# The second transfer of every shift row issued by ScalarE, with new orders, a new list of loads and five matmuls on ones

**Trace summary.** The page is one execution under the profiler, slowest core; times in us unless marked ns, Lnnn a source line. Parts: engine busy times, 40 slices in busy tenths (PEclk is TensorE's granted clock), DMA queues, the critical chain, the costliest instruction groups (busy, mean ns, idle before and its releaser), DMA issues.

```text
span 187.6 us, 4131 instructions; the slowest of 8 cores (184.5 to 187.6 us)
## 1 busy us (share of the span) xinstructions
PE 175.5 (94%) x1524; PEld 152.8 (81%) x1524; DVE 134.4 (72%) x380; ACT 117.5 (63%) x254; POOL 84.2 (45%) x99
## 2 busy tenths in 40 slices
...
DMA packets 7503, 11.78 MB, mean 63 GB/s; under 512 B 1493, under 2 KB 2874, under 8 KB 7482
## 3 DMA queue, kind: packets, MB, share of 16 engines
q1 hardware_dynamic: 7482, 11.51, 20.8%
...
HBM read 10.89 MB, written 0.52 MB: 61 GB/s over the span
## 4 chain that ended last, share of the span: by engine, by line
PE 64%; ACT 9%; DVE 7%; DMA 7%; SPq 7%; issue 4%; POOL 0%; DVEq 0%
PE bank L1058 55%; SPq L817 7%; PE bank L1191 4%; DMA stage<-in_w 4%; ACT kstack L1400 3%; PE bank L1294 2%; DMA ident<-in_ident 2%; PE bank L1149 2%; PE bank L1232 1%; ACT probs L1413 1%; ACT split L1383 1%; ACT qstack L1392 1%; DVE key_split L1631 1%; DMA qstack<-max_row 1%; ACT key_split L1388 1%
## 5 line engine op out<-in xcount | busy, mean ns | idle before, releaser
L1413 ACT ACTIVATE probs<-bank 128x512 f32<-128x512 f32 x56 | 29.9, 595 | 3.9 <-PE bank L1058 3.8
L1662 DVE CUSTOM_DVE_ANT_0 bank<-bank,behind 128x384 f32<-128x384 f32 (+3 forms) x64 | 29.4, 525 | 1.1 <-PE bank L1058 1.0
L1436 ACT ACTIVATE gelu<-bank,cols 128x256 f32<-128x256 f32 x32 | 15.1, 478 | 20.1 <-PE bank L1058 20.1
L1058 PE MATMUL bank<-turned_hi,up_w_hi 128*128 128x256 f32 x64 | 18.8, 293 | 1.0 <-DVE turned_lo L1556 1.0
L1829 POOL TENSOR_TENSOR hid_lo<-gelu,hid_hi 128x256 fp32r<-128x256 f32 x11 | 8.5, 772 | 23.0 <-DVE hid_hi L1690 18.4
L1058 PE MATMUL bank<-down_w_hi,hid_hi 128*128 128x256 f32 x64 | 18.2, 284 | 0.0
L1058 PE MATMUL bank<-turned_lo,up_w_hi 128*128 128x256 f32 x64 | 18.1, 282 | 0.0
L1058 PE MATMUL bank<-turned_hi,up_w_lo 128*128 128x256 f32 x64 | 18.1, 282 | 0.0
L1058 PE MATMUL bank<-down_w_hi,hid_lo 128*128 128x256 f32 x64 | 18.0, 282 | 0.0
L1058 PE MATMUL bank<-down_w_lo,hid_hi 128*128 128x256 f32 x64 | 17.9, 280 | 0.0
L1836 POOL TENSOR_SCALAR_AFFINE_SELECT probs<-probs 128x256 f32<-128x256 f32 (+1 forms) x24 | 11.7, 503 | 12.9 <-ACT probs L1413 12.5
...
## 6 DMA issues: line engine op xcount, KB each, us to landing
...
```

Source lines behind the costliest of these rows:

```text
L1058: return nc.tensor.matmul(out, stationary, moving, start=start, stop=stop, **kw)
L1413: last = nc.scalar.activation(probs[u][:], src[:], ACT.Exp, scale=SCALE)
L1436: last = nc.scalar.activation(into[:], src[:, 0:TH], ACT.Gelu_apprx_tanh, bias=col("b11" if l else "b10", c))
L1662: last = nc.vector.tensor_tensor_reduce(scores, scores, behind[:, T - n_keys:], -1.0, 3e38, ALU.add, ALU.min, neg_max[h][:, i, 4 * g + j:4 ...
```

**Timings so far.**

| what | value |
|---|---|
| time, median of 3 runs | 191.22 us (190.83 to 191.6) |
| time of the profiled execution | 189.35 us |
| its span on the slowest core, core 0 | 187.6 us (all cores: 184.5 to 187.6) |
| TensorE matmul busy | 175.5 us (94%) |
| VectorE busy | 134.4 us (72%) |
| ScalarE busy | 117.5 us (63%) |
| GpSimd busy | 84.2 us (45%) |
| chain that ended last, by engine | PE 64%, ACT 9%, DVE 7%, DMA 7%, SPq 7% |
| DMA | 11.78 MB, mean 63 GB/s |

**Reference program.**

```python
# layer 0
x = x + softmax(q(x) @ k(ctx).T / 4) @ v(ctx) @ Wo + bo
x = x + gelu(x @ W1 + b1) @ W2 + b2
# layer 1
h = ln(x); x = x + causal_softmax(rope(q(h)) @ rope(k(h)).T / 4) @ v(h) @ sa_wo + sa_bo
h = ln(x); x = x + softmax(rope(q(h)) @ rope(k(ctx)).T / 4) @ v(ctx) @ ca_wo + ca_bo
h = ln(x); out = x + gelu(h @ fc1_w + fc1_b) @ fc2_w + fc2_b
```

**Change tried.** SyncE keeps the first DMA of every shift row. The second becomes a step of its own, `maxsend`, which ScalarE issues behind the eviction of the row; the scores wait for both. The scheduler's table has the SyncE part of `maxrow` at 0.5 instead of 0.95 and `maxsend` at 0.4 on ScalarE. The list of loads, the fillers, the placements (`MOVED`), the priorities (`LEAN`, `NUDGE`) and one weight of the scheduler (`FAVOUR`) have new values, and with them the order of the steps on every engine. `WARM_UPS` is 5 instead of 4. The tables `MOVED`, `LEAN` and `NUDGE` are left out here.

```diff
@@ -79,15 +79,16 @@
 CTX_W = ["ck0", "ck1", "cv0", "cv1"]
 
 LOADS = [
-    ("wload", "wq0", 0), ("wload", "x0", 0), ("const", "few_rows"), ("const", "ident"), ("const", "ck0"),
-    ("wload", "x1", 0), ("const", "ctx"), ("const", "behind"), ("wload", "w10", 2), ("const", "ck1"),
-    ("wload", "w20", 3), ("wload", "w10", 1), ("const", "ctx_rows1"), ("wload", "w10", 3), ("wload", "wv1", 0),
-    ("const", "cv0"), ("wload", "wo0", 0), ("wload", "w20", 1), ("const", "rope_cos"), ("wload", "w10", 0),
-    ("const", "cv1"), ("const", "ctx_sin"), ("fetch", 0), ("wload", "w20", 0), ("const", "cols"), ("wload", "wk1", 0),
-    ("const", "ctx_cos"), ("wload", "co1", 0), ("const", "rope_sin"), ("fetch", 1), ("const", "norm2"),
-    ("wload", "w20", 2), ("const", "norm1"), ("wload", "wq1", 0), ("const", "rows_late"), ("const", "norm3"),
-    ("wload", "w21", 0), ("wload", "wo1", 0), ("wload", "w11", 0), ("wload", "w21", 2), ("wload", "w11", 1),
-    ("wload", "w21", 3), ("wload", "cq1", 0), ("wload", "w11", 2), ("wload", "w11", 3), ("wload", "w21", 1),
+    ("wload", "x0", 0), ("const", "ident"), ("const", "few_rows"), ("wload", "wq0", 0), ("wload", "x1", 0),
+    ("const", "ck0"), ("const", "ctx"), ("const", "cv0"), ("wload", "w10", 1), ("wload", "wv1", 0),
+    ("wload", "w10", 2), ("const", "behind"), ("const", "ctx_rows1"), ("wload", "w20", 3), ("wload", "w10", 0),
+    ("const", "ck1"), ("wload", "w20", 1), ("wload", "wo0", 0), ("fetch", 1), ("const", "rope_cos"),
+    ("const", "ctx_sin"), ("const", "ctx_cos"), ("const", "cv1"), ("const", "cols"), ("wload", "w20", 2),
+    ("fetch", 0), ("const", "rows_late"), ("wload", "w10", 3), ("wload", "wq1", 0), ("wload", "w20", 0),
+    ("const", "norm2"), ("wload", "wk1", 0), ("wload", "co1", 0), ("const", "rope_sin"), ("const", "norm1"),
+    ("const", "norm3"), ("wload", "w11", 2), ("wload", "wo1", 0), ("wload", "w11", 0), ("wload", "w21", 2),
+    ("wload", "w21", 0), ("wload", "w21", 3), ("wload", "cq1", 0), ("wload", "w21", 1), ("wload", "w11", 3),
+    ("wload", "w11", 1),
 ]
 
 CONSTS = ("ident", "ctx", "cols", "ck0", "few_rows", "ctx_rows1", "cv0", "ck1", "cv1", "ctx_cos", "ctx_sin",
@@ -96,9 +97,10 @@
 N_COLS = 16
 
 FILL = {
-    ("cpeak", 2, 0, 0, 0): 1, ("cscore", 2, 0, 2): 3, ("cscore", 2, 1, 0): 4, ("cscore", 2, 1, 2): 1,
-    ("peak", 0, 2, 0): 1, ("qflip", 1, 0, 0, 0): 1, ("qflip", 1, 1, 0, 0): 3, ("shift", 1, 0, 0): 1,
-    ("shift", 2, 0, 0): 2, ("turn", "x", 1, 1, 0): 9, ("turn", "x", 2, 1, 0): 2, ("up", 2, 0, 0): 1,
+    ("cpeak", 2, 0, 0, 0): 1, ("cscore", 2, 1, 0): 3, ("cscore", 2, 1, 2): 1, ("cvals", 2): 5, ("cweigh", 0, 0, 1): 1,
+    ("cweigh", 2, 0, 1): 1, ("cweigh", 2, 1, 1): 1, ("peak", 0, 2, 0): 1, ("peak", 1, 0, 0): 1,
+    ("qflip", 1, 0, 1, 0): 1, ("qflip", 2, 1, 0, 0): 1, ("shift", 1, 0, 0): 1, ("shift", 1, 0, 3): 2,
+    ("shift", 2, 0, 0): 2, ("shift", 2, 0, 1): 1, ("turn", "x", 1, 1, 0): 9, ("turn", "x", 2, 1, 1): 2,
 }
 POOL_UNITS = {"bank": 8, "probs": 6, "raw": 2, "sine": 1, "split": 2, "key": 1, "hid": 4, "stage": 4,
               "out_t": 1, "heads_out": 1, "feed": 1, "max_row0": 2, "max_row1": 2}
@@ -131,7 +133,8 @@
     "cpeak": [("pe", 0.26), ("dve", 0.6)],
     "peak": [("pe", 0.32), ("dve", 0.55)],
     "shift": [("pe", 0.2), ("act", 0.26)],
-    "maxrow": [("sp", 0.95), ("lat", 0.65), ("dma", 0.1), ("lat", 0.9)],
+    "maxrow": [("sp", 0.5), ("lat", 0.65), ("dma", 0.1), ("lat", 0.9)],
+    "maxsend": [("act", 0.4), ("lat", 1.65)],
     "cscore": [("pe", 0.46), ("act", 0.48)],
     "score": [("pe", 0.25), ("act", 0.48)], "dscore": [("pe", 0.24), ("act", 0.5), ("pool", 0.44)],
     "cweigh": [("pe", 0.48), ("act", 0.53)],
...
-WARM_UPS = 4
+WARM_UPS = 5
...
-FAVOUR = 242.15
+FAVOUR = 10.38
...
@@ -589,10 +595,12 @@
                 for g in range(2):
                     bank(("cpeak", l, h, i, g), "dve", deps=[("qflip", l, h, i, g), ("cflip", l)])
             for g in range(2):
-                bank(("shift", l, h, g), "act", **{f"max_row{h}": [("dma", ("maxrow", l, h, g))]}, deps=[("cpeak", l, h, i, g) for i in range(TPH)])
+                bank(("shift", l, h, g), "act", **{f"max_row{h}": [("dma", ("maxrow", l, h, g)), ("act", ("maxsend", l, h, g))]},
+                     deps=[("cpeak", l, h, i, g) for i in range(TPH)])
                 add(("maxrow", l, h, g), [("shift", l, h, g)])
+                add(("maxsend", l, h, g), [("shift", l, h, g)])
             for c in range(GROUPS):
-                bank(("cscore", l, h, c), "act", deps=[("maxrow", l, h, c // 2)], follows=("cscore", l, h, c - 1) if c else None,
+                bank(("cscore", l, h, c), "act", deps=[("maxrow", l, h, c // 2), ("maxsend", l, h, c // 2)], follows=("cscore", l, h, c - 1) if c else None,
                      probs=[("pe", ("cweigh", l, h, c // 2))])
             for w in range(2):
                 holds = {weighed_pool(l, h): [("pe", ("tokens", l, h, i)) for i in range(TPH)]} if w == 0 else {}
@@ -618,14 +626,15 @@
             flips += [("kflip", 1, hh, t, g // 2) for hh in range(h + 1) for t in range(TPH)]
             for b in range(len(PEAK_BANKS[h])):
                 bank(("peak", h, g, b), "dve", deps=flips + [("const", "behind")])
-            row_free = {f"max_row{h}": [("dma", ("maxrow", 1, h, g))]}
+            row_free = {f"max_row{h}": [("dma", ("maxrow", 1, h, g)), ("act", ("maxsend", 1, h, g))]}
             bank(("shift", 1, h, g), "act", **row_free, deps=[("peak", h, g, b) for b in range(len(PEAK_BANKS[h]))])
             self.add(("maxrow", 1, h, g), [("shift", 1, h, g)])
+            self.add(("maxsend", 1, h, g), [("shift", 1, h, g)])
             n_banks = len(SCORE_BANKS[h])
             for b, entries in enumerate(SCORE_BANKS[h]):
                 k = entries[0][1]
                 before = (score_kind(h, b - 1), h, g, b - 1) if b else (score_kind(h, n_banks - 1), h, g - 1, n_banks - 1)
-                bank((score_kind(h, b), h, g, b), "act", deps=[("maxrow", 1, h, g)],
+                bank((score_kind(h, b), h, g, b), "act", deps=[("maxrow", 1, h, g), ("maxsend", 1, h, g)],
                      follows=before if b or g else None, probs=[("pe", ("weigh", h, g, k))])
             for k in range(key_tiles(h)):
                 holds = {"bank": [("act", ("weighed", h, g))]} if k == 0 else {}
@@ -1036,11 +1045,9 @@
                     _, l, h, g = step
                     sp.wait_ge(*end_of("act", ("shift", l, h, g)))
                     n = 4 if l == 1 else H // 2
-                    for p in range(2):
-                        at = HR * p + SHIFT_ROW
-                        sp.dma_start(qstack[h][at:at + 1, n * g // 2:n * (g + 1) // 2, :].bitcast(F32),
-                                     max_row[h][p:n:2, unit(f"max_row{h}", ("shift", l, h, g)), :].bitcast(F32)) \
-                          .then_inc(max_loaded[l, h, g], 16)
+                    sp.dma_start(qstack[h][SHIFT_ROW:SHIFT_ROW + 1, n * g // 2:n * (g + 1) // 2, :].bitcast(F32),
+                                 max_row[h][0:n:2, unit(f"max_row{h}", ("shift", l, h, g)), :].bitcast(F32)) \
+                      .then_inc(max_loaded[l, h, g], 16)
                 elif kind == "store":
                     h = step[1]
                     sp.wait_ge(*end_of("dve", ("out", 2, h)))
@@ -1328,6 +1335,15 @@
                 if ("pe", kind) in done:
                     act.wait_ge(*end_of("pe", step))
                 src = bank_of(step) if ("bank", step) in plan.unit else None
+                if kind == "maxsend":
+                    _, l, h, g = step
+                    n = 4 if l == 1 else H // 2
+                    act.wait_ge(*end_of("act", ("shift", l, h, g)))
+                    at = HR + SHIFT_ROW
+                    nc.scalar.dma_start(qstack[h][at:at + 1, n * g // 2:n * (g + 1) // 2, :].bitcast(F32),
+                                        max_row[h][1:n:2, unit(f"max_row{h}", ("shift", l, h, g)), :].bitcast(F32)) \
+                             .then_inc(max_loaded[l, h, g], 16)
+                    continue
                 if kind == "wsplit":
                     _, w, j = step
```

More of the change, by code:

```diff
@@ L177 @@
[L177 to L186, removed]
@@ new lines @@
+    ("hid", 2, 1, 7): "dve", ("kflip", 1, 0, 0, 0): "act", ("kflip", 1, 0, 0, 1): "act", ("kflip", 1, 0, 1, 1): "act",
+    ("kflip", 1, 1, 0, 0): "act", ("kflip", 1, 1, 0, 1): "act", ("kflip", 1, 1, 1, 1): "act", ("lo", 0, 0, 0): "pool",
+    ("lo", 0, 1, 1): "pool", ("lo", 1, 1, 0): "pool", ("lo", 1, 1, 1): "pool", ("lo", 2, 0, 0): "pool",
+    ("qflip", 0, 0, 0, 1): "dve", ("qflip", 0, 1, 0, 1): "dve", ("qflip", 0, 1, 1, 1): "dve",
+    ("qflip", 1, 0, 0, 1): "dve", ("qflip", 1, 1, 0, 1): "dve", ("qflip", 1, 1, 1, 0): "dve",
@@ L207 @@
 SWITCH = 3.0
-FAVOUR = 242.15
+FAVOUR = 10.38
 LEAN = {
[L211 to L237, removed]
-    ("out", (2, 0)): 285.2, ("out", (2, 1)): -10.9, ("peak", (1, 0)): 9259.4, ("peak", (1, 1)): -679.7,
```

(93 more changed lines are left out.)

175 lines of the change are left out of this document (82 added, 93 removed), and 76 rows, old and new, of tables (LEAN, MOVED, NUDGE).

**Estimate beforehand.** TensorE was taken to bound the kernel, busy 175.5 of 187.6 us. From 191.2 us, less 1.0 (start) and 0.8 (shift rows), plus 0.5 (ScalarE's issues), the forecast was 189.9 us, range 187.8 to 192.0 us.

**Outcome.** The edit cost 0.94% of the run time.

The changed kernel takes 191.75 us (median of 21 executions) where the kernel before, timed beside it, takes 189.78 us: a ratio of 1.0094 (95% interval 1.0064 to 1.0124), so it is slower by 0.9%. The ratio leaves out slow executions (two of the 21 of the change, 193.43 and 193.92 us), so it is not quite the quotient of the two medians. The forecast was 189.9 us after 191.2 us.

The account below looks back on a forecast made before the run.

Parts of the forecast that it names:

- The new orders: Order of steps on every engine: counted at zero, since wins must come from already small idle time; five more fillers.
- the queue of loads: At the start: the later queue of weight loads may take back some of the 1.5 us, so 1 us is counted.
- ScalarE's issues: Sixteen DMA issues in ScalarE's order, some 9 us, eight in the self-attention; mostly hidden behind TensorE, cost counted 0.5 us.
- The start: Kernel start: a fifth matmul on ones covers TensorE's 0.72 us gap and its speed rises earlier; gain counted 1 us.
- The shift rows: Weight loads for score matmuls wait 1.9 us in seven places; second transfer on ScalarE shortens waits, gain counted 0.8 us.
- The way to the other side: Half of the sixteen issues delay exponentials or evictions TensorE waits for, 4.6 us less 1.8 us gains: about 194.0 us.

**Why the prediction was wrong.**

The main cause of the slowdown is the new list of loads. It puts 896 KB of bias rows, needed only in layer 1, ahead of a 256 KB weight piece that the lists of ScalarE and VectorE have in front of work for TensorE. On the slowest core the piece landed 8.54 us after its issue, and TensorE idled 2.13 us. With that one load moved behind the weights, and nothing else changed, the kernel took 189.88 us, and in a second run 189.74 us: ratios to the kernel before of 0.9998 and 0.9982 (intervals to 1.0032 at most), where the change stands at 1.0094.

That the 191.75 us lie inside the forecast range of 187.8 to 192.0 us is luck: the sum started from 191.2 us, the median of three executions, and the kernel before took 189.78 us beside the change. A gain of 1.3 us was forecast, and about 2 us were lost.

Point by point:

- *The new orders and the list of loads were counted at zero, with a remark that the queue of loads may take back a part of the start's gain.* This is the step that failed: its reason weighed only what new orders could win, not what a load set ahead of others could cost. The first feed-forward begins 1.5 us later on the median core and 2.0 us later on the latest; that is the late piece. Another 0.6 us go between layer 1 and the end, on every core alike (126.3 us for 125.7). With both transfers back on SyncE that stretch is 126.5 us, and with the load moved it is 126.4 us, so neither ScalarE's issues nor the load make it: it is left to the remaining new orders and fillers, and which of them is open.
- *The start was to gain 1 us because TensorE speeds up earlier.* It does: the 256-column products take 0.28 us at 9.4 us on core 0, where they took 0.41 us at 10.4 us. But only three of the eight cores were slow there before the change, though they are the three slowest of all, and the first weight is loaded later, so that TensorE waits 0.76 us for it. The first products with the keys of the context begin 0.4 us earlier on the median core (15.3 us for 15.7) and 0.8 us earlier on the latest (16.3 for 17.1), where 1 us was forecast, and the late piece then eats that. With the load moved, the first feed-forward begins at 37.1 us on the median core (37.3 before the change) and at 38.1 us on the latest (39.4), so a small gain is there. The fifth matmul on ones could not be shown to matter: with four the ratio is 1.0104, with five 1.0094.
- *The shift rows were to gain 0.8 us, as the waits for them shrink.* They shrank from 1.9 us to 0.4 us, but that isn't where the move pays. With both transfers back on SyncE the changed kernel is 3.0 us slower (ratio 1.025), and nearly all of it arises ahead of the first feed-forward, which begins 2.1 us later on the median core and 2.7 us later on the latest: SyncE issues the late weight piece at 28.9 instead of 26.5 us on the median core, and the granted clock falls on four cores of the profile instead of one. In these orders the gain is SyncE's time for loads, a term that the prediction did not have.
- *ScalarE's issues were to cost 0.5 us, most of it hidden.* In the new orders the cost can't be seen (126.3 us with, 126.5 us without, from layer 1 to the end). In the old orders the same issues, each right behind its eviction, cost 7 us (197.24 us, ratio 1.0372): two of them ahead of exponentials took 0.77 us of ScalarE each, and the granted clock fell to 0.66 or 0.83 over 10 us on every core. In the new lists another instruction often stands between the eviction and its issue (on core 0 an eviction at 102.90, an exponential at 103.18, the issue at 103.30 us); that this spares the cost is argued, not shown. The way to the other side that the prediction named, exponentials held up by the issues, is thus real in the old orders and avoided by the new ones.

The Trainium skill (DMA: Bandwidth & Descriptors, "Issuing engines are not separate DMA queues") says that issuing from several engines saves only the issue time, which is usually small beside the transfer. The traces agree: a shift row's issue took 0.57 us, where a load of 4 KB (`ctx_cos`) landed 2.6 us after its issue. But in a queue the issues add up, and four of them held the late weight piece back by 2.4 us.

One thing makes such a wait dearer than its length. The time is that of the slowest of eight cores. On the slowest core of the change the granted clock was 0.56 between 37.7 and 41.4 us, where the idle 2.13 us end, and 0.98 before and 1.00 after. In its 21 executions, 27 of 168 cores have a mean granted clock of 0.991 or less; their spans are 190.2 us on average, the others' 187.4 us, and in 17 of the 21 such a core is the slowest. With the load moved it is one core of 136. The Trainium skill (TensorE: Matmul & The Clock Gate, "HAM oscillation — how this bites in real kernels") tells of a matmul kernel in which the waits for DMAs throttle TensorE again at every step of its loop; here it is one wait on some cores.

The kernel before has nearly the same share of such cores (21 of 152 in the executions timed beside these kernels), so the lower clock alone doesn't set the change apart from it. Why the moved load makes good even the 0.6 us that stay lost after layer 1 begins, two profiles show in part: on the latest core layer 1 begins at 61.2 us with the load moved and at 61.8 us before the change. That the spared clock has a share in it is argued from the counts, not shown.
